# A selective scan on one core: TensorE forms B times delta x per pair and step from bf16 limbs, and VectorE takes three eighths of each decay multiply

## The diff under test

Five things change together. First, the product B * delta x is formed by TensorE: per slot, for each of 8 pairs, each half a of the pairs and each batch half b, one matmul of 9 rows by 64 by 64 multiplies limbs of B (weights) by limbs of delta x (moving) straight into psX: 32 matmuls per slot, in four row groups. VectorE's multiply by B and the copy bt go. A slot is now 8 pairs of each half a and all 64 channels. Secondly, the nine rows hold the pairs of three limbs of B with three of delta x; they are stored to DRAM (ub) after the limbs are cut and read back one period later into um. The limb passes cover three quantities (delta, delta x, B) in place of two. Thirdly, VectorE takes the last 192 of each 512 columns of the decay multiply, GpSimd the first 320. Fourthly, the channel rows are split by batch half, so that each delta matmul becomes two of 64 output columns, in different halves of the array. Fifthly, the state layout is [half a, step, 16 pairs, channel], the loops are unrolled by 6 chunks in place of 3, y is stored once per chunk, and x of the next layer is loaded and stored in the new layout.

```diff
-        hb = [sb(f"h{k}", [128, T, PAIRS, HALF]) for k in range(3)]
-
-        row = [sb(f"row{k}", [128, 16, 2, COLS], BF16) for k in range(3)]
-        al = sb("al", [128, 3, 16, 128], BF16)
-        cz = [sb(f"cz{k}", [128, PAIRS // 2, 2, 48]) for k in range(3)]
+        hb = [sb(f"h{k}", [128, 2, T, 16, HALF]) for k in range(3)]
+
+        row = [sb(f"row{k}", [128, 16, COLS], BF16) for k in range(2)]
+        al = [sb(f"al{k}", [128, 16, HALF], BF16) for k in range(2)]
+
+        um = [sb(f"um{k}", [128, 2, HALF, T * 16], BF16) for k in range(2)]
+        cz = [sb(f"cz{k}", [128, PAIRS // 2, 4, 16]) for k in range(2)]
...
-        xprev = sb("xprev", [128, 2, COLS])
+        xprev = sb("xprev", [128, 2, 2, T * 16])
...
-        psX = ps("psX", [128, 2, 32, PAIRS])
+        psX = ps("psX", [128, 2, 2, 512])
...
+        ub = nc.dram_tensor("ub", [2, 6, 2, 128, T * 16], BF16, kind="Internal").ap()
...
-                n = (b - a + 1) // 3
+                n = (b - a + 1) // 6
                 out.append(("loop", a, n))
                 nxt = FIRST[l + 1] + 2 if l < 2 else TOTAL + 2
-                out += [("one", p) for p in range(a + 3 * n, nxt)]
+                out += [("one", p) for p in range(a + 6 * n, nxt)]
...
-            def rows_out(c, c0):
-
-                k = c0 % 3
-
+                if l == 1:
+                    sp.dma_start(x_dram[1][bass.ds(at_c, 1), :, :].rearrange("c p n -> (c p) n"), xin[c0 % 3][:]).then_inc(S["s_x1s"], 16)
+                if l == 2:
+                    by_half = x_dram[2].rearrange("c p (t a x) -> a c p t x", t=T, a=2)
+                    for a in range(2):
+                        sp.dma_start(by_half[a, bass.ds(at_c, 1), :, :, :].rearrange("c p t x -> (c p) t x"), xin[c0 % 3][:, 80 * a:80 * a + 80]).then_inc(S["s_x1s"], 16)
+
+            def limbs_out(c, c0):
+
+                k = c0 % 2
                 sp.wait_ge(S["s_p2"], c + 1)
                 for r in LIMB9:
-                    if r % 3 == 0:
-                        sp.dma_start(row[k][r:128:16, :, :, :], d3[:, r // 3, :]).then_inc(s_row[k], 16)
-                    else:
-                        sp.dma_start(row[k][r:128:16, :, 0, :], d3[:, r // 3, zone]).then_inc(s_row[k], 16)
-
-            def store_y(c, c0, half, l):
-
-                at_t, there = [snap(sp, (c - FIRST[l]) * T + t) for t in range(T)], snap(sp, c * YG + (2 * half + 2))
+                    sp.dma_start(row[k][r:128:16, :, :], d3[:, :, 0, r // 3, :]).then_inc(s_row[k], 16)
+                for a in range(2):
+                    sp.dma_start(ub[k, :, a].rearrange("q n x -> n q x"), d3[:, a, 1:3, :, :].rearrange("p q l x -> p (q l) x")).then_inc(S["s_us"], 16)
+
+            def limbs_in(c, c0):
+
+                k, there, free = c0 % 2, snap(sp, c * 32 + 32), snap(sp, c * SLOTS - SLOTS)
+                sp.wait_ge(S["s_us"], there)
+                wait(sp, S["s_dxb"], free, (c0 - 1) * SLOTS)
+                for r in LIMB9:
+                    j, i = r // 3, r % 3
+                    sp.dma_start(um[k][r:128:32, :, :, :], ub[k, j:4 + i:3 + i - j].rearrange("q a (b n) x -> (a b) q (n x)", b=2)).then_inc(s_um[k], 16)
+
...
-                    t, es = s // 2, slice(32 * (s % 2), 32 * (s % 2) + 32)
-                    now = hb[k][:, t, :, es]
+                    t, es = s // 2, slice(512 * (s % 2), 512 * (s % 2) + 512 - HALF * DV)
+                    now = columns(hb[k])[:, :, t, es]
                     if t == 0:
-                        before = hb[(k + 2) % 3][:, T - 1, :, es]
+                        before = columns(hb[(k + 2) % 3])[:, :, T - 1, es]
                     else:
-                        before = hb[k][:, t - 1, :, es]
+                        before = columns(hb[k])[:, :, t - 1, es]
...
+            def limb(j):
+                return d3[:, :, :, j, :].rearrange("p a q x -> p q a x")
+
+            def three_by_half():
+                return psS[:, three].rearrange("p (q a x) -> p q a x", q=3, a=2)
+
+            def decay(p, p0, k, s):
+                t, es = s // 2, slice(512 * (s % 2) + 512 - HALF * DV, 512 * (s % 2) + 512)
+                now = columns(hb[k])[:, :, t, es]
+                before = columns(hb[(k + 2) % 3])[:, :, T - 1, es] if t == 0 else columns(hb[k])[:, :, t - 1, es]
+                if s == 0:
+                    dve.wait_ge(S["s_exp"], p * STEPS + STEPS)
+                if t == 0 and p0 in FIRST:
+                    nc.vector.memset(now, 0.0).then_inc(S["s_v"], 1)
+                else:
+                    wait(dve, S["s_h"], p * SLOTS + (s - 1), p0 * SLOTS + s - 1)
+                    nc.vector.tensor_tensor(now, now, before, ALU.mult).then_inc(S["s_v"], 1)
+
             def period(p, k, ls, p0):
                 c, c0, l2 = p + 2, p0 + 2, ls[3]
                 kx = c0 % 3
+                if ls[1] is not None and DV:
+                    decay(p, p0, k, 0)
+                    decay(p, p0, k, 1)
                 for s in range(SLOTS):
-                    t, es = s // 2, slice(32 * (s % 2), 32 * (s % 2) + 32)
+                    t, es = s // 2, slice(512 * (s % 2), 512 * (s % 2) + 512)
                     if ls[1] is not None:
                         n = p * SLOTS + (s + 1)
 
+                        now = columns(hb[k])[:, :, t, es]
                         dve.wait_ge(S["s_dxb"], n)
-                        if s == 0:
-                            dve.wait_ge(S["s_bt"], p + 1)
-                        b_t = bt[k][:, t * PAIRS:(t + 1) * PAIRS].unsqueeze(1).broadcast_to([128, 32, PAIRS])
-                        nc.vector.tensor_tensor(psX[:, s % 2], psX[:, s % 2], b_t, ALU.mult).then_inc(S["s_m"], 1)
-
-                        now = hb[k][:, t, :, es]
-                        dve.wait_ge(S["s_m"], n)
+                        if DV:
+                            dve.wait_ge(S["s_v"], n)
                         dve.wait_ge(S["s_u"], n)
-                        nc.vector.tensor_tensor(now, now, psX[:, s % 2].rearrange("p e n -> p n e"), ALU.add).then_inc(S["s_h"], 1)
+                        nc.vector.tensor_tensor(now, now, psX[:, s % 2], ALU.add).then_inc(S["s_h"], 1)
+                        if s + 2 < SLOTS and DV:
+                            decay(p, p0, k, s + 2)
...
-                        dve.wait_ge(S["s_bt"], c + 1)
-                        nc.vector.tensor_tensor(psS[:, bone], psS[:, zone], xin[kx][:], ALU.mult).then_inc(S["s_dd"], 1)
+                        nc.vector.tensor_tensor(psS[:, done], psS[:, zone], xin[kx][:], ALU.mult).then_inc(S["s_dd"], 1)
                     if s == R1_SLOT:
                         dve.wait_ge(S["s_p0"], c + 1)
-                        nc.vector.tensor_tensor(psS[:, both], psS[:, both], d3[:, 0], ALU.subtract).then_inc(S["s_r1"], 1)
+                        nc.vector.tensor_tensor(three_by_half(), three_by_half(), limb(0), ALU.subtract).then_inc(S["s_r1"], 1)
                     if s == P2_SLOT:
                         dve.wait_ge(S["s_p1"], c + 1)
-                        nc.vector.tensor_tensor(d3[:, 2], psS[:, both], d3[:, 1], ALU.subtract).then_inc(S["s_p2"], 1)
+                        nc.vector.tensor_tensor(limb(2), three_by_half(), limb(1), ALU.subtract).then_inc(S["s_p2"], 1)
...
-                        wait(act, S["s_m"], (c - 2) * SLOTS, (c0 - 2) * SLOTS)
-                        nc.scalar.activation(bt[kx][:], psS[:, bone], ACT.Copy).then_inc(S["s_bt"], 1)
...
-                            act.wait_ge(s_row[(c0 - 1) % 3], thirds(c - 1, c0 - 1) * ROWS)
-                        nc.scalar.activation(d3[:, 0], psS[:, both], ACT.Copy).then_inc(S["s_p0"], 1)
+                            act.wait_ge(s_row[(c0 - 1) % 2], halves(c - 1, c0 - 1) * ROWS)
+                            act.wait_ge(S["s_us"], c * 32)
+                        nc.scalar.activation(d3[:, :, :, 0, :], three_out, ACT.Copy).then_inc(S["s_p0"], 1)
                     if i == P1_STEP and l2 is not None:
                         act.wait_ge(S["s_r1"], c + 1)
-                        nc.scalar.activation(d3[:, 1], psS[:, both], ACT.Copy).then_inc(S["s_p1"], 1)
-
-                    if i == YQ_STEP and ls[4]:
-                        n4 = p + (3 - FIRST[1])
-                        act.wait_ge(S["s_yl"], (n4 + 1) * 16)
-                        wait(act, S["s_tr"], n4, p0 + 3 - FIRST[1])
-                        for b in range(2):
-                            nc.scalar.activation(yq[:, :, :, b, :], yld[:, :, 64 * b:64 * b + 64].rearrange("r i (q e) -> r i q e", q=4),
-                                                 ACT.Copy).then_inc(S["s_yq"], 1)
-
+                        nc.scalar.activation(d3[:, :, :, 1, :], three_out, ACT.Copy).then_inc(S["s_p1"], 1)
...
-            def dx_broadcast(c, c0, k, s):
-                t = s // 2
+            def products(c, c0, s):
+
+                k, t, hf = c0 % 2, s // 2, s % 2
+                if s == 0:
+                    pe.wait_ge(s_um[k], halves(c, c0) * ROWS)
```

(137 more changed lines are left out.)

64 lines of the change are left out of this document (29 added, 35 removed).

## The program it belongs to

```python
def _ssm_layer(x, A_log, Dp, W_dbc, W_dt, b_dt):
    A = -jnp.exp(A_log)
    dbc = jnp.einsum('ble,ce->blc', x, W_dbc)
    delta, Bm, Cm = jnp.split(dbc, [DT_RANK, DT_RANK + N_STATE], axis=-1)
    delta = jax.nn.softplus(jnp.einsum('blr,er->ble', delta, W_dt) + b_dt)
    dA = jnp.exp(delta[..., None] * A)
    dBx = (delta * x)[..., None] * Bm[:, :, None, :]

    def combine(c1, c2):
        a1, h1 = c1
        a2, h2 = c2
        return (a1 * a2, h1 * a2 + h2)
    _, hs = jax.lax.associative_scan(combine, (dA, dBx), axis=1)
    y = jnp.einsum('blen,bln->ble', hs, Cm)
    return y + Dp * x
for i in range(NUM_LAYERS):
    x = _ssm_layer(x, A_log[i], D[i], W_dbc[i], W_dt[i], b_dt[i])
    if i < NUM_LAYERS - 1:
        b, l, d = x.shape
        x = x[:, :l // 2 * 2].reshape(b, l // 2, 2, d).mean(axis=2)
...
h = _L0_tok_ref(x, ...)
h = h + _L0_attn_ref(_layernorm(h, axis=-1), ...)
h = h + _L0_ffn_ref(_layernorm(h, axis=-1), ...)
return h
```

## Baseline

| | before |
|---|---|
| median of 3 runs | 8270.7 us (8266.28 to 8271.67) |
| the profiled execution | 8271.07 us, its span 8269.1 us |
| VectorE busy | 7342.6 us (89%) |
| TensorE matmuls busy | 7016.7 us (85%), 43998 matmuls |
| GpSimd busy | 6187.3 us (75%) |
| ScalarE busy | 4738.7 us (57%) |
| mean granted TensorE clock | 0.57 of 2.4 GHz |
| DMA | 221.95 MB, 579385 packets, mean 27 GB/s |

### Profiler output for the unedited kernel

How to read it: one execution, slowest core, us unless ns; L and a number is a source line. 1 busy time by engine, 2 the same in 40 slices (tenths; PEclk the granted TensorE clock), 3 DMA queues, 4 the chain that set the end, 5 groups by cost and what they waited for, 6 DMA issues and landing times. The chain is left out here.

```text
span 8269.1 us, 154433 instructions
## 1 busy us (share of the span) xinstructions
PE 7016.7 (85%) x43998; PEld 2912.8 (35%) x43998; DVE 7342.6 (89%) x7888; ACT 4738.7 (57%) x10919; POOL 6187.3 (75%) x2676
## 2 busy tenths in 40 slices
PE   6888888888888888888888888888888888859979
PEld 2333333333333333333333333333333333236645
DVE  6999999999999999999999999999999999943358
ACT  5666666666666666666666666666666666523322
POOL 6888888888888888888888888888888888800000
PEclk9655555555555555555555555555555555565569
DMA  1101100100111011001111111111111111120000
GB/s 28 25 23 25 25 24 24 25 25 23 25 25 25 23 25 25 24 24 25 32 35 35 36 36 34 35 35 36 36 35 36 35 36 36 26 35 0 0 0 15
DMA packets 579385, 221.95 MB, mean 27 GB/s; under 512 B 361722, under 2 KB 579037, under 8 KB 579294
## 3 DMA queue, kind: packets, MB, share of 16 engines
q1 hardware_dynamic: 579294, 220.82, 10.7%
HBM read 56.87 MB, written 33.95 MB: 11 GB/s over the span
## 5 line engine op out<-in xcount | busy, mean ns | idle before, releaser
L266 POOL TENSOR_TENSOR h<-h 128x1024 f32<-128x1024 f32 x2624 | 6126.6, 2348 | 1031.8 <-DVE h L303 890.3
L402 ACT ACTIVATE h<-psD 128x480 f32<-128x480 f32 (+1 forms) x6312 | 3529.8, 589 | 2189.9 <-PE psD L482 2166.6
L303 DVE TENSOR_TENSOR h<-h,psX 128x1024 f32<-128x1024 f32 x2630 | 3211.2, 1221 | 298.6 <-POOL h L266 211.8
L482 PE MATMUL psD<-row,al 32*128 32x160 bf16 x16832 | 2835.1, 317 | 462.2 <-ACT h L402 429.3
L298 DVE TENSOR_TENSOR psX<-psX,bt 128x1024 f32<-128x1024 f32 x2630 | 3220.7, 1225 | 4.1 <-PE psX L425 4.1
L494 PE MATMUL psC<-h,cz 128*32 128x320 f32 x16832 | 2629.6, 717 | 5.2 <-DVE h L303 3.0
L482 PEld LDWEIGHTS psD<-row,al 32*128 32x128 bf16 x16832 | 1382.2, 116 | 2041.9 <-ACT h L402 1636.4
L425 PE MATMUL psX<-row,sel 32*128 32x512 bf16 x5260 | 1528.2, 577 | 543.9 <-DVE h L303 508.0
L425 PEld LDWEIGHTS psX<-row,sel 32*128 32x128 bf16 x5260 | 268.5, 98 | 2092.6 <-DVE h L303 1349.6
L494 PEld LDWEIGHTS psC<-h,cz 128*32 128x32 f32 x16832 | 414.7, 137 | 512.7 <-issue 359.5
L699 POOL TENSOR_TENSOR hT<-hx,hT 128x352 f32 (+1 forms) x17 | 15.7, 924 | 670.0 <-ACT hx L918 670.0
(11 more groups left out here) (122 smaller groups left out, 4009.4 us busy)
## 6 DMA issues: line engine op xcount, KB each, us to landing
row<-d SPq DMA_DIRECT2D x789, 80.0 KB
row<-d SPq DMA_DIRECT2D x1578, 40.0 KB
y<-ysb SPq DMA_DIRECT2D x2630, 8.0 KB, 1.7
yld<-y SPq DMA_DIRECT2D x112, 160.0 KB, 2.4
xin<-xT_in SPq DMA_DIRECT2D x150, 80.0 KB, 1.8
xprev<-xT_in SPq DMA_DIRECT2D x75, 160.0 KB, 2.6
x<-xin SPq DMA_DIRECT2D x113, 80.0 KB, 2.2
xprev<-x SPq DMA_DIRECT2D x37, 160.0 KB, 2.5
```

The source lines that it names most:

```text
L266: nc.gpsimd.tensor_tensor(now, now, before, ALU.mult).then_inc(S["s_u"], 1)
L303: nc.vector.tensor_tensor(now, now, psX[:, s % 2].rearrange("p e n -> p n e"), ALU.add).then_inc(S["s_h"], 1)
L402: nc.scalar.activation(hb[ke][:, :, :, e0:e0 + ne].rearrange("p t n e -> p (t n) e"), psD[i % 2][:, 0:ne * COLS].rearrange("p (e c) -> p c ...
L482: last = nc.tensor.matmul(psD[i % 2][:, v * COLS:(v + 1) * COLS], al[r, l, j + v, :], row[k][r, j + v, 0, :], start=True, stop=True)
```

## On the chip

Change in run time: +27.0%.

| | before | after |
|---|---|---|
| median | 8271.19 us (8266.28 to 8272.33) | 10498.92 us (10496.82 to 10503.17) |
| ratio | | 1.2695, 95% interval 1.2673 to 1.2717 |
| TensorE matmuls busy | 7016.7 us (85%) | 9806.3 us (93%), 139730 matmuls |
| VectorE busy | 7342.6 us (89%) | 6112.7 us (58%) |
| GpSimd busy | 6187.3 us (75%) | 4938.7 us (47%) |

The kernel is 2228 us slower, 27%. First the groups of the changed kernel in 2000 to 3000 us, the lines that answer to the earlier trace rows: busy us, mean ns | idle time before and what ended it.

The account below looks back on a forecast made before the run. TensorE was to bound the recurrence: 23.0 - 5.8 + 8.5 = 25.7 us, hence 25.8 us per chunk, 0.9 less than before; 8270 - 263 x 0.9 = 8030 us, range 7250 to 9500.

Parts of the forecast that it names:

- VectorE's load: Recurrence, per chunk: 12.2 us of additions, 5.5 of decays and 2 of small work make 20 us on VectorE.
- Four row groups run side by side: Products in the recurrence: four row groups should run at once, judged from two selector matmuls ending together after 0.60 us.
- 55 ns of streaming: Each product of 64 columns on TensorE streams in some 55 ns; eight in a row per group take 0.43 us.
- 0.85 us per slot: Eight products per row group on TensorE, if a weight load as long as the stream comes between; 8.5 us per chunk.
- TensorE's sum: TensorE per chunk in the recurrence: 23.0 us busy, minus 5.8 removed, plus 8.5 of products, 25.7 us.
- the selector matmuls: TensorE matmuls for psX that the change removes; their 5.8 us per chunk were subtracted from TensorE's busy time.
- The forecast's slow case: Loads and products on TensorE go one by one, 1.6 us per slot, 33 us per chunk, 9,900 us; slower overall 0.44.
- that case (22 us): Recurrence, per chunk: even if the VectorE and GpSimd decay multiplies never overlap, 10 x (1.46 + 0.55) + 2 = 22 us.

## Review

### Why the prediction was wrong

**What was right.** VectorE gave up the bound and TensorE took it. VectorE's load was forecast at 20 us per chunk and measured at 20.9. Four row groups run side by side, as forecast: four products start within 12 ns of one another. The two 64-column halves of a delta matmul also run side by side, six in 0.61 us; with the products' operands adjacent, making the two halves one wide matmul cost time (9137 against 8805 us).

**The step that failed.** The forecast priced a product of 64 columns at 55 ns of streaming, scaled from delta matmuls of 160 columns, and at most doubled that for the weight load: 0.85 us per slot, 8.5 us per chunk. The 55 ns are less than a plain share of the 0.57 us that three such matmuls took (76 ns), but they proved right for adjacent columns: 53 ns. The matmul that gave the price reads adjacent columns; the products read both operands 160 bytes apart. A round of four products takes 160 ns, a slot's eight rounds 1.28 us, a chunk's ten slots 12.8 us in place of 8.5. A load of 64 such weight columns lasts 263 ns, one of 64 adjacent columns 146 ns. This stride is the main cause of the measured 10499 us, 2228 above the kernel before: with the same number of matmuls and loads, but adjacent operands, the kernel took 8805 us, so 1694 of the 2228 us (76%) are the stride. With the weights alone adjacent it took 9794 us: 705 us come from the weights' stride and 988 us from the moving operand's. The rounds were 160 ns with both strided, 127 ns with the moving one strided and 53 ns with neither.

The Trainium skill's page SBUF — State Buffer (section on the DMA port swizzle) says that SBUF reads in lines of 16 bytes and that each access which crosses to a new line pays a penalty, which for bf16 leaves a stride of up to 8 elements free. The stride here is 80 elements, and the runs agree that it costs; the 2 ns per moving column and the 160 ns per round are this case's own.

**The step behind it.** The forecast took 23.0 - 5.8 + 8.5 us as TensorE's sum: it let the selector matmuls, which the change removes, give back all of their busy time, and let TensorE never wait. Even with the measured 12.8 us of rounds this sum gives only 30.0 us per chunk, about 9140 us (an estimate: 3.3 us more than before in 263 chunks). Measured were 35.5 us. So of the 2469 us between the forecast and the result the price of a round explains some 1110, and the form of the sum some 1360. Counted from each matmul's start to the next one's, the selector's 5.8 us had mostly been covered by others: they took only 1.6 us of TensorE's turn per chunk, and the products take 10.5 us. In the kernel after, matmuls are busy 33.7 us of a chunk, and TensorE still waits for 1.8. With adjacent operands the products still take 5.9 us, and the delta matmuls drop from 12.7 to 10.3 us beside them, so a chunk takes 29.0 us against 26.7 before. The change was slower even with a round of 53 ns, in which the weight load costs nothing: that load, on which the forecast's range turned, was not what decided between faster and slower.

**The other way.** The forecast's slow case was right in direction and wrong in mechanism: it let loads and products go out one by one at 50 ns a pair and gave 9,900 us. They went out four at a time; each four took 160 ns, so a slot's products took 1.28 us and not the 1.6 us of that case. The kernel was slower than 9,900 us all the same, because that case used the same sum. One matmul of 512 columns per row group took 8737 us, only 68 us less than eight adjacent small ones.

**The remaining 534 us.** With adjacent operands 534 us stay above the kernel before. Part of it is probably the loop of 6 chunks. Once in six chunks (every 212 us) TensorE stands still for 3.2 to 3.6 us before a slot's products, released by nothing that the profile shows. The kernel after, TensorE, around one of them:

```profile
2234.83 0.47 PE L522 MATMUL psD<-row,al 25*64 25x160 bf16 x4 [0.54 <-ACT h L439]
2238.59 1.20 PE L466 MATMUL psX<-um 9*64 9x64 bf16 x21 [3.29 <-issue]
```

Five such gaps in 28.2 chunks are 0.6 us per chunk, about 160 us in all (an estimate). The kernel before has none over 1.6 us in the same stretch. The instruction queue of the page moved 0.77 MB before and 19.32 MB after:

```profile
q8 instruction: 1179, 19.32, 0.8%
```

The Trainium skill's page Runtime: NRT & Kernel Launch, section Instruction fetch mechanics, says that a taken branch whose target lies outside the two pages of instructions at hand makes the engine wait until the target is fetched. The period of six chunks and the bytes agree with it. With one product of 512 columns in place of eight the instruction queue moved only 9.99 MB, and the gaps stayed, 3.2 to 3.6 us once in six chunks; so it is not the number of bytes that sets their length. No run took the unrolling back, so the loop as their cause is read from the traces and not shown.

The rest, some 370 us, stays open. Two readings are left, neither tested. One is that the products hold all four row groups where two selector matmuls held two, and that the delta matmuls wait for them: products and delta matmuls together take 16.2 us per chunk with adjacent operands and 15.8 us with one product of 512 columns, against 14.3 us before, though in the latter the products' own turn is only 1.4 us. The other is the granted clock. Before, about a tenth of the stretch of 2000 to 3000 us stood at 2.4 GHz (mean granted clock 0.55), and the matmuls that form y from the state and C, here called y matmuls, lasted 713 ns on average; with adjacent operands all of them lasted as long as at 1.2 GHz, 741 ns, which for the y matmuls alone is 0.4 us per chunk, some 100 us in all (an estimate). VectorE's share is not in it: with adjacent operands and without the share the kernel took 8752 us.

**VectorE's three eighths.** They gained nothing: 10477 us without, 10499 us with them. GpSimd was forecast at 14.6 us per chunk and took 18.8. In 254 of 282 pairs the two multiplies start within 0.25 us of one another, VectorE's lasts 0.56 to 0.67 us and GpSimd's is drawn out; in the other 28, one per chunk, GpSimd starts 0.44 us ahead and both last 1.9 us. By the mean, 640 columns take 1898 ns beside VectorE's share and should take 1.48 us by the 2369 ns of 1024 columns alone. The Trainium skill's page GPSIMD Engine Reference, section Key points, says that GpSimd contends with VectorE instructions that have two SBUF inputs; the trace agrees, with 0.4 us per multiply. The forecast had allowed for that case (22 us), and it never bound.

### What to carry to other kernels

Price a small matmul from one that reads with the same stride: in bf16, columns 160 bytes apart made a round of load and product three times as long as adjacent ones (160 against 53 ns). If the operands go through DRAM anyway, write them there or read them back in the order in which TensorE takes them, so that its 64 columns are adjacent. The runs with adjacent operands left the transfers as they were and formed other values; what the transfers would cost in such an order was not measured. And before counting a removed matmul as a gain, look at how much of TensorE's turn it had: busy time that ran beside other row groups was mostly free already (5.8 us of selector matmuls held 1.6 us of the turn).

### What the runs showed of the hardware

With both operands adjacent, loads of weights hid fully behind the stream of the same row group: the products of a row group started 53 ns apart, 64 columns at 1.2 columns per ns, with a load before each product, although one load lasted 141 ns on average.

An array half is worth having: two delta matmuls of 64 output columns on different row groups took about as long as one of 128 (0.61 and 0.58 us for three pairs and three wide ones), and let products of other row groups start among them; with the products' operands adjacent, the wide form cost 331 us more.

The granted clock has to be read with the matmuls' own times. Before, the eight y matmuls took 0.75 us at 7123.78 us, where the granted clock reads 1.00 (2.4 GHz), and 1.29 us at 7132.32 us, where it reads 0.50 (1.2 GHz):

```profile
7123.78:7124.50 0.72, 0.72 (x8) 0.16 (x8) 0.69 (x2) 0.66 (x2) 0.72 (x1) 1.00 0.21 50
7132.32:7133.60 1.28, 1.28 (x9) 0.20 (x8) 1.28 (x2) 0.95 (x3) 1.28 (x2) 0.50 0.06 13
```

After, the column reads 1.00 through the whole recurrence and first leaves it at about 9,500 us, yet the same eight matmuls take 1.29 us throughout:

```profile
3011.45 1.29 PE L535 MATMUL psC<-h,cz 128*32 128x320 f32 x8
```

So the mean of 0.966 for the kernel after against 0.57 before is no sign of a faster TensorE; by its y matmuls, every one of which up to 9,400 us lasts 741 or 742 ns by itself, it ran at the lower level, 1.2 GHz, all through the recurrence. In 2000 to 3000 us the y matmuls averaged 713 ns before and 741 ns after:

```profile
L494 PE MATMUL psC<-h,cz 128*32 128x320 f32 x2392 | 371.6, 713 | 0.1
```

```profile
L535 PE MATMUL psC<-h,cz 128*32 128x320 f32 x1808 | 292.7, 741 | 0.0
```

These 4% are little beside the 2228 us of the change, but not beside the 370 us that stay open.
